# Cross-attention in a decoder kernel: transposing the probabilities on VectorE in 32x32 blocks, and weighting the values in sixteen small tiles of TensorE

## The chip, the cores and the metric

The kernel runs on one core of one Trainium2 chip. The metric is the device time of one execution in microseconds (us). Engines are named as in the profile: PE is TensorE (PEld its weight loads), DVE VectorE, ACT ScalarE, POOL GpSimd, SP SyncE, which issues most DMAs here.

## The reference

One decoder layer over x of 4 batches, 2048 positions, 512 features: causal self-attention, cross-attention onto 154 context rows with 16 heads of 32 features, and a mixture of 8 small experts, each with a residual and a layer norm. The change touches the cross-attention alone, which is, cut:

```python
v = (values @ Wv.T).reshape(N, -1, 16, 32)
k = (keys @ Wk.T).reshape(N, -1, 16, 32)
q = (query @ Wq.T).reshape(N, Sq, 16, 32)
scores = jnp.einsum('nqhd,nkhd->nhqk', q, k)
scores = jnp.where(mask == 0, jnp.float32(NEG), scores)
attn = jax.nn.softmax(scores / jnp.sqrt(jnp.float32(32)), axis=-1)
out = jnp.einsum('nhqk,nkhd->nqhd', attn, v).reshape(N, Sq, 512)
return out @ Wo.T
```

## The kernel before, in words

Two programs follow each other. `attention_part` makes the context's keys and values and the self-attention, tile by tile, and stores its rows in DRAM. `post_part` does the rest in 16 groups of 4 tiles of 128 rows.

`post_part` is software-pipelined by hand. The string `SCHEDULE` holds eight rows of steps, `PLANS` keeps of it what a pass over a group needs, and every engine walks the same list and runs its own part of each step in order; semaphores tie the engines together. A pass of the loop (kind `QAMF`, 13 of the 16 groups) works on four groups at once: the queries of one (`q`), the attention of the one before (`a`), output product, layer norm and gate of the next (`m`), and the mixture of the oldest (`f`). The kinds `Q`, `QAW`, `QAM` ahead of the loop and `AMF`, `MF`, `F` behind it are the same rows with steps left out.

The attention of a group has eight steps (0 to 7), one for 2 of the 4 tiles and 4 of the 16 heads, that is 8 pairs of tile and head. A step n goes through these stages, spread over three rows of `SCHEDULE`:

- `scores.n`: PE writes 8 score blocks of 128x154 into the four PSUM banks `scores` (L1073, 32 rows of the array each). DVE adds the mask, takes the row maximum and writes `probs[n % 2]` (L1253), and makes the exponent's shift (L1256).
- `exps.n`: ACT takes 8 exponentials of 128x154 with their sums (L1173), in two halves.
- `norm.n`: DVE takes the reciprocals of the sums (L1262), POOL multiplies the probabilities by them in three pieces (L974, L976).
- `pT.n.0` to `pT.n.2`: PE transposes the normalised probabilities, 4 blocks of 128x128 each for the first 128 keys of a head, and 2 for the 26 keys that are left (L1083, L1087), into the PSUM ring `trp` of two banks; ACT copies each of the three results to `pT` (L1163, L1166).
- `pv.c`, after every second step: PE weights the values of four heads, 4 products of 32 output columns (`vm`, L1098) and one for the remaining keys (`vr`, L1100), into the ring `mmp`.
- `oT.c`: ACT and DVE split the result into a high and a low part (L1178, L1267).

The other steps that the text speaks of: `x1T`, `x2T`, `hT` are transposes on PE (L1040) whose results ACT and DVE split (L1147, L1234); `xq` makes queries, `wo` the output product, `gate` the gate, `yv` and `yw` the mixture, twelve (or seven) PE products of 512 columns each; `wa` adds the residual on DVE (L1275, L1277); `ranks` and `weigh` are DVE's part of the routing; `qe` and `ye` are copies on ACT.

Of the kernel before, what the change touches and what calls it, by code (L numbers as in the profile page):

```python
# [109 lines left out]
def attention_part(nc, xT, rest, ident, ready, ctx, fold, x_rows, xT_tiles, wqk_d, wvT_d, slope_d, x1_d):  # L110
# [80 lines left out]
    with ExitStack() as scope:  # L191
# [12 lines left out]
        with ExitStack() as early:  # L204
# [131 lines left out]
        def _(pool):  # L336


            pool.memset(ctx_vr[:], 0.0).then_inc(c_preset, 1)
# [210 lines left out]
        def _(dve):  # L550
# [10 lines left out]
            dve.tensor_scalar(mask_row[:], mask_in[:], 0, NEG, ALU.is_equal, ALU.mult).then_inc(c_mask_made, 1)  # L561
            dve.wait_ge(c_preset, 1)
            for b in range(B):
                dve.wait_ge(c_v_full, b + 1)

                dve.tensor_copy(ctx_vm[:, b, :], bank[b][:])
                src = bank[4 + b][0:CREM, :].rearrange("p (c r d) -> p c r d", c=C, r=4)
                for r in range(4):
                    last = dve.tensor_copy(ctx_vr[32 * r:32 * r + CREM, b, :, r * DH:(r + 1) * DH], src[:, :, r, :])
                last.then_inc(c_v_kept, 1)  # L570
# [70 lines left out]
def post_part(nc, ident, ready, wg_d, x1_d, kT_d, vm_d, vr_d, mask_d, bg_d, alpha_d, gain_d, shift_d, out_d):  # L641
# [4 lines left out]
    TR = T * P  # L646

# [17 lines left out]
        pT.0.0 pT.0.1 xq.3 norm.1 qe.3 ranks pT.0.2 scores.2 x1T.0 wo.0 gate_exp exps.2.0 wa.0 wo.1 exps.2.1 wa.1 split.0  # L665
        pT.1.0 pT.1.1 wo.2 norm.2 weigh x1T.1 pT.1.2 x2.0 scores.3 x1T.2 wa.2 wo.3 x2.1 exps.3.0 pv.0 wa.3 exps.3.1 oT.0
        pT.2.0 pT.2.1 yv.0 norm.3 hT.0 pT.2.2 x2.2 scores.4 x1T.3 yw.0 ye.0 xq.0 x2.3 exps.4.0 qe.0 exps.4.1 split.1
        pT.3.0 pT.3.1 yv.1 norm.4 ys.0 hT.1 pT.3.2 scores.5 x2T.0 yw.1 ye.1 y.0 pv.1 exps.5.0 exps.5.1 oT.1
        pT.4.0 pT.4.1 yv.2 norm.5 ys.1 hT.2 pT.4.2 scores.6 x2T.1 yw.2 ye.2 y.1 gate.0 exps.6.0 ga.0 exps.6.1
        pT.5.0 pT.5.1 yv.3 norm.6 ys.2 hT.3 pT.5.2 scores.7 x2T.2 yw.3 ye.3 y.2 pv.2 exps.7.0 exps.7.1 oT.2 split.2  # L670
        pT.6.0 pT.6.1 gate.1 norm.7 ys.3 x2T.3 ga.1 pT.6.2 scores.0 xq.1 qe.1 y.3 gate.2 exps.0.0 ga.2 exps.0.1 split.3
        pT.7.0 pT.7.1 gate.3 norm.0 ga.3 pT.7.2 scores.1 tanh xq.2 moments exps.1.0 silu qe.2 pv.3 exps.1.1 oT.3
# [4 lines left out]
            wo.0 wa.0 wo.1 ranks wa.1 gate_exp x2.0 wo.2 wa.2 x2.1 wo.3 wa.3 x2.2 weigh x2.3 yv.0 hT.0 yw.0 ye.0 x2T.0 yv.1 ys.0  # L677
# [21 lines left out]
    TRANSPOSES = ("x1T", "pT", "x2T", "hT")  # L699
    SPLIT = ("x1T", "x2T", "hT")  # L700
    PRODUCTS = ("xq", "pv", "wo", "gate", "yv")
# [28 lines left out]
    with ExitStack() as scope:  # L730
# [74 lines left out]
        scores = scope.enter_context(nc.psum_tensor("p_scores", [P, 4, 512], F32))  # L805
        trp = [scope.enter_context(nc.psum_tensor(f"p_trp{i}", [P, 512], F32)) for i in range(2)]
# [73 lines left out]
        def _(sp):  # L880
# [13 lines left out]
            def load_keys(g):  # L894
                b = g // (NT // T)
                sp.dma_start(mask_row[:], mask_d[bass.ds(b, 1)].broadcast_to([P, CTX])).then_inc(keys_in, 16)
# [3 lines left out]
            def load_values(g):  # L900
                b = g // (NT // T)
                sp.dma_start(vm[:], vm_d[bass.ds(b, 1)].rearrange("a p n -> p (a n)")).then_inc(values_in, 16)
                sp.dma_start(vr[:].rearrange("p c n -> p (c n)"), vr_d[bass.ds(b, 1)].rearrange("a p n -> p (a n)")) \
                  .then_inc(values_in, 16)

            def body(a, first=False, more=2):
                if not first:
                    for t in range(T):
                        sp.wait_ge(mo_a_ready, (a - 1) * T + t + 1)
                        if t < 2:  # L910
                            load_residual(a - 1, t + 2)
                        else:
                            load_residual(a, t - 2)
                if more > 0:
                    sp.wait_ge(s_out, a * NH + NH)
                    load_keys(a + 1)
                if more > 1:
                    sp.wait_ge(s_full, a * NH + NH + 1)
                    load_x1(a + 2)
                if more > 0:  # L920
                    sp.wait_ge(oT_ready, a * C + C)
                    load_values(a + 1)
# [10 lines left out]
            body(0, first=True)  # L933
            with sp.Fori(0, G - 3) as i:
                body(i + 1)
            body(G - 2, more=1)
            body(G - 1, more=0)
            for t in range(T - 2):
                sp.wait_ge(mo_a_ready, (G - 1) * T + t + 1)
                load_residual(G - 1, t + 2)  # L940

        @block.gpsimd
        def _(pool):
# [4 lines left out]
            pool.memset(probs_end[0][:], 0.0).then_inc(constants, 1)  # L948
            pool.memset(probs_end[1][:], 0.0).then_inc(constants, 1)
            pool.memset(eps[:], EPS).then_inc(constants, 1)  # L950
            pool.memset(minus_one[:], -1.0).then_inc(constants, 1)
            pool.wait_ge(constants, 8)
# [4 lines left out]
            pool.wait_ge(constants, 11)  # L957
# [526 lines left out]
```

## Time and profile before

| what | value |
|---|---|
| median of 3 runs | 2807.65 us (2803.19 to 2808.95) |
| profiled execution, its own time | 2808.98 us |
| its span in the trace | 2807.5 us |
| PE busy over the span | 2558.5 us (91%) |
| DVE, ACT, POOL busy | 1367.5, 1199.2, 780.9 us |
| stretch of `post_part`, from its first instruction on PE | from 1309 us of the span to its end |

A busy PE is not PE at its peak: its products are pipelined and their ends are modelled. The averages mix two programs; `attention_part` fills the span up to 1309 us, and the change is to the second one.

### The profile page before, as it was taken

The numbers are of one execution on the slowest core, as the hardware profiler recorded it, in microseconds if no ns is written. First come the engines' busy times: TensorE is split into PE (matmuls) and PEld (weight loads), VectorE is DVE, ScalarE is ACT, GpSimd is POOL, SyncE is SP. The second block draws the span as 40 slices with busy tenths as digits, with TensorE's granted clock in tenths as the row PEclk, the third lists the DMA queues.
The fourth block names the chain that finished last, engine by engine and source line by source line (L and its number), as shares of the span: only waits on it lengthen the run. The fifth ranks groups of instructions, "written<-read, shape, count | busy, mean of one in ns | idle before, by whom it ended". The sixth has DMA issues, their size and how long they took to land.

```text
span 2807.5 us, 45866 instructions
## 1 busy us (share of the span) xinstructions
PE 2558.5 (91%) x14248; PEld 2014.1 (72%) x14248; DVE 1367.5 (49%) x4703; ACT 1199.2 (43%) x3491; POOL 780.9 (28%) x1205
## 2 busy tenths in 40 slices
PE   8999999999999999996579899898998999988986
PEld 4778888887888888885356676666666666766665
DVE  1433344333433343333346666666666666666654
ACT  1321232212321232122666566655666666666641
POOL 2110011100110011001234544345444454434542
PEclk9999999999999999998799999999999999999988
DMA  3210021001210111004001111111111111111100
GB/s 138 100 44 31 23 65 57 30 23 44 71 38 23 34 65 42 27 23 134 20 24 48 55 48 46 40 45 55 45 49 31 54 55 44 51 40 45 40 23 30
DMA packets 59860, 133.43 MB, mean 48 GB/s; under 512 B 7586, under 2 KB 10787, under 8 KB 59684
## 3 DMA queue, kind: packets, MB, share of 16 engines
q1 hardware_dynamic: 43172, 77.01, 8.9%
q0 software_dynamic: 16512, 54.38, 5.5%
q8 instruction: 72, 1.18, 0.2%
q14 instruction: 104, 0.85, 0.1%
HBM read 93.78 MB, written 37.59 MB: 47 GB/s over the span
## 4 chain that ended last, share of the span: by engine, by line
PE 22%; DVE 13%; ACT 11%; issue 6%; POOL 1%; DMA 0%; DVEq 0%; SPq 0%; ACTq 0%; POOLq 0%
ACT post_probs L1173 7%; PE p_mmp L55 5%; PE p_mmp L56 5%; PE p_mmp L57 5%; DVE post_probs L1253 4%; PE p_trp L1040 2%; PE p_trp L1083 2%; PE p_scores L1073 2%; DVE post_oT_lo L1267 1%; DVE post_x1T_lo L1234 1%; ACT post_oT_hi L1178 1%; DVE post_hT_lo L1234 1%; DVE post_stats L1360 1%; ACT post_y L1197 1%; PE p_mmp L1100 1%
## 5 line engine op out<-in xcount | busy, mean ns | idle before, releaser
L1173 ACT ACTIVATE post_probs<-post_probs,post_shift 128x154 f32<-128x154 f32 x1024 | 420.2, 415 | 133.5 <-DVE post_shift L1256 121.1
L974 POOL TENSOR_TENSOR post_probs<-post_probs,post_inv_sum 128x512 f32<-128x512 f32 x256 | 261.4, 1040 | 395.9 <-DVE post_inv_sum L1262 395.7
L537 ACT ACTIVATE attn_pT_hi<-a_trp 128x512 fp32r<-128x512 f32 (+3 forms) x160 | 85.1, 533 | 548.9 <-PE a_trp L464 548.9
L1253 DVE CUSTOM_DVE_ANT_0 post_probs<-p_scores,post_mask_row 128x154 f32<-128x154 f32 x1024 | 253.5, 313 | 43.3 <-PE p_scores L1073 37.4
L55 PE MATMUL scores<-attn_xT_hi,attn_qT_lo 128*128 128x512 f32 (+3 forms) x640 | 229.6, 359 | 7.4 <-issue 4.8
L57 PE MATMUL scores<-attn_xT_hi,attn_qT_hi 128*128 128x512 f32 (+3 forms) x640 | 230.0, 359 | 0.0
L56 PE MATMUL scores<-attn_xT_lo,attn_qT_hi 128*128 128x512 f32 (+3 forms) x640 | 229.6, 359 | 0.0
L55 PE MATMUL a_mmp<-attn_v_hi,attn_pT_lo 128*128 128x512 f32 x544 | 222.6, 409 | 1.8 <-DVE attn_pT_lo L604 1.8
L57 PE MATMUL a_mmp<-attn_v_hi,attn_pT_hi 128*128 128x512 f32 x544 | 213.3, 392 | 0.0
L56 PE MATMUL a_mmp<-attn_v_lo,attn_pT_hi 128*128 128x512 f32 x544 | 212.2, 390 | 0.0
L612 DVE CUSTOM_DVE_ANT_0 attn_probs<-scores,attn_alibi 128x512 f32<-128x512 f32 (+3 forms) x160 | 97.9, 612 | 225.1 <-PE scores L57 219.5
L1173 ACT ACTIVATION_READ_ACCUMULATOR post_probs<-post_probs,post_shift 128x1 f32 x1024 | 195.0, 190 | 0.0
L1083 PEld LDWEIGHTS p_trp<-ident,post_probs 128*128 128x128 f32 x1024 | 121.2, 143 | 91.8 <-issue 82.9
L1083 PE MATMUL p_trp<-ident,post_probs 128*128 128x128 f32 x1024 | 139.2, 277 | 49.0 <-DVE post_x1T_lo L1234 45.8
L387 POOL DMA_DIRECT2D x<-attn_res x64 | 37.5, 586 | 470.5 <-DVE attn_res L634 452.1
L604 DVE TENSOR_TENSOR attn_pT_lo<-a_trp,attn_pT_hi 128x512 fp32r<-128x512 f32 (+3 forms) x160 | 97.0, 607 | 127.9 <-ACT attn_pT_hi L537 126.8
L1040 PE MATMUL p_trp<-ident,post_x 128*128 128x128 f32 x512 | 87.5, 298 | 67.9 <-DVE post_x1T_lo L1234 33.3
L382 POOL TENSOR_TENSOR attn_spread<-attn_moments,attn_eps 128x1 f32<-128x1 f32 x64 | 11.9, 187 | 462.0 <-DVE attn_moments L629 462.0
L55 PEld LDWEIGHTS scores<-attn_xT_hi,attn_qT_lo 128*128 128x128 f32 x640 | 120.7, 189 | 25.8 <-issue 8.4
L1163 ACT ACTIVATE post_pT<-p_trp 128x512 f32<-128x512 f32 x256 | 136.4, 586 | 2.4 <-PE p_trp L1083 2.4
L56 PEld LDWEIGHTS scores<-attn_xT_lo,attn_qT_hi 128*128 128x128 f32 x640 | 120.8, 189 | 17.4
L57 PEld LDWEIGHTS scores<-attn_xT_hi,attn_qT_hi 128*128 128x128 f32 x640 | 120.9, 189 | 15.6
(224 smaller groups left out, 6319.1 us busy)
## 6 DMA issues: line engine op xcount, KB each, us to landing
attn_x_in<-xT_tiles_in SPq DMA_DIRECT2D x64, 256.0 KB, 2.7
attn_res<-x_rows_in POOLq DMA_DIRECT2D x64, 256.0 KB, 2.9
x<-attn_res POOLq DMA_DIRECT2D x64, 256.0 KB, 2.4
post_x<-x SPq DMA_DIRECT2D x16, 1024.0 KB, 5.3
post_x_res<-x SPq DMA_DIRECT2D x64, 256.0 KB, 2.6
result<-post_y POOLq DMA_DIRECT2D x64, 256.0 KB, 2.4
post_kT<-ctx_kT SPq DMA_DIRECT2D x16, 308.0 KB, 3.6
post_vm<-ctx_vm SPq DMA_DIRECT2D x16, 256.0 KB, 3.0
```

The source lines that it names most:

```text
L55: pe.matmul(out, ll, rh, start=start, stop=False, skip_group_check=skip)
L56: pe.matmul(out, lh, rl, start=False, stop=False, skip_group_check=skip)
L57: return pe.matmul(out, lh, rh, start=False, stop=stop, skip_group_check=skip)
L537: act.activation(pT[m % 2][0][:, 0:w], trp[bank_of("tr", kind, key)][:, 0:w], ACT.Copy) \
L604: dve.tensor_tensor(pT_lo[:, 0:w], trp[k][:, 0:w], pT_hi[:, 0:w].bitcast(F32), ALU.subtract).then_inc(tr_free[k], 1)
L612: dve.tensor_tensor_reduce(probs[i % 2][:, start:start + w], scores[k][:, 0:w], bias[:, at:at + w], 1.0, CUT, ALU.add, ALU.max, chunk_max[ ...
L974: pool.tensor_tensor(main, main, inverse[:, first:first + 4].broadcast_to([P, 4, P]), ALU.mult).then_inc(probs_ready, 1)
L1040: last = pe.transpose(out[:, c * P:(c + 1) * P], src[:, c * P:(c + 1) * P], ident[:])
L1083: last = pe.transpose(out[:, r * P:(r + 1) * P], probs[at % 2][:, 4 * k + r, 0:P], ident[:])
L1163: act.activation(pT[:, 0:4, t * P:(t + 1) * P], trp[k][:].rearrange("p (r n) -> p r n", r=4), ACT.Copy).then_inc(tr_free[k], 1)
L1173: act.activation(head, head, ACT.Exp, bias=shift[:, at % 2, j:j + 1], scale=float(DH) ** -0.5, accum_out=row_sum[:, at % 2, j:j + 1]).then ...
L1253: dve.tensor_tensor_reduce(probs[n % 2][:, j, :], scores[:, j % 4, at:at + CTX], mask_row[:], 1.0, CUT, ALU.add, ALU.max, row_max[:, j:j + ...
```

## The change: what it does

The probabilities are laid out in five blocks of 32 keys (154 keys are padded to 160; the padded keys get a mask of -3e38), as `probs[partition, step % 4, block, pair, 32]`, with four buffers in place of two. POOL still normalises them, in three pieces (step `tp`). Then DVE transposes each 32x32 block in place, in two instructions per step of 512 and 768 columns (step `tb`, behind the next step's scores). PE's transposes and ACT's copies of them (`pT`) are gone.

`pv` is now 80 products per group of four heads: 5 key blocks times 4 quarters of the partitions times 4 heads, each with 32 rows and 32 columns of the array and 128 columns of probabilities. Its results no longer go to `mmp` but into the last 128 columns of the four `scores` banks. So a `pv` waits until DVE has read the scores that are there, and the next `scores` waits until `oT` has read out the result (`out_ready`). The values are loaded four times over, once for each quarter of the partitions. SP's loads are now steps of the schedule (`values`, `res`, `keys`, `rows`).

```diff
@@ SCHEDULE (row 2 of eight, and row 5)
-        pT.2.0 pT.2.1 yv.0 norm.3 hT.0 pT.2.2 x2.2 scores.4 x1T.3 yw.0 ye.0 xq.0 x2.3 exps.4.0 qe.0 exps.4.1 split.1
+        tp.3 res.1 yv.0 hT.0 x2.2 scores.4 tb.3 x1T.3 yw.0 ye.0 xq.0 x2.3 exps.4.0 qe.0 exps.4.1 split.1
...
-        pT.5.0 pT.5.1 yv.3 norm.6 ys.2 hT.3 pT.5.2 scores.7 x2T.2 yw.3 ye.3 y.2 pv.2 exps.7.0 exps.7.1 oT.2 split.2
+        tp.6 yv.3 ys.2 hT.3 scores.7 tb.6 x2T.2 yw.3 ye.3 y.2 pv.2 exps.7.0 exps.7.1 oT.2 split.2
@@ buffers
-        probs = [sb(f"probs{i}", [P, HALF, CTX]) for i in range(2)]
-
-        probs_end = [sb(f"probs_end{i}", [P, HALF, 32]) for i in range(2)]
-        pT = sb("pT", [P, 5, TR])
+        probs = sb("probs", [P, 4, BLOCKS, HALF, Q])
...
+        attended = scores[:, :, OUT:OUT + P].rearrange("p a (t s) -> p a t s", t=T)
@@ POOL
-                    if what == "norm":
+                    if what == "tp":
                         g = q if t == 0 else a
...
+                        sums = inv_sum[:, t % 2, :].unsqueeze(1).unsqueeze(3)
+                        for part in (slice(0, 2), slice(2, 4), slice(4, 5)):
+                            blocks = probs[:, t % 4, part]
+                            over = [P, part.stop - part.start, HALF, Q]
+                            pool.tensor_tensor(blocks, blocks, sums.broadcast_to(over), ALU.mult) \
+                                .then_inc(probs_ready, 1)
@@ PE, scores
                         pe.wait_ge(s_out, g * NH + at)
-
+                        if at < 2 and a is not None:
+                            pe.wait_ge(out_ready, a * C + C - 1)
+                        elif at >= 4 or (at >= 2 and kind != "QAW"):
+                            pe.wait_ge(out_ready, a * C + at // 2 - 1)
@@ PE, pv
+                        pe.wait_ge(turned, a * (2 * NH) + 4 * at + 4)
+                        if at < C - 1 or q is None:
+                            pe.wait_ge(s_out, a * NH + min(2 * at + 4, NH))
+                        else:
+                            pe.wait_ge(s_out, q * NH + 2)
...
+                        steps = slice(2 * (at % 2), 2 * (at % 2) + 2)
+                        for j in range(BLOCKS):
+                            for quarter in range(4):
+                                rows = slice(Q * quarter, Q * quarter + Q)
+                                for r in range(4):
+                                    h = 4 * at + r
+                                    last = pe.matmul(scores[r * DH:(r + 1) * DH, quarter, OUT:OUT + P],
+                                                     v[rows, j, h * DH:(h + 1) * DH],
+                                                     probs[rows, steps, j, 2 * r:2 * r + 2, :],
+                                                     start=(j == 0), stop=(j == BLOCKS - 1), skip_group_check=True)
+                        last.then_inc(out_full, 1)
@@ DVE
+                def turn_step(n):
+                    g = q if n == 0 else a
+                    for part in (slice(0, 2), slice(2, 5)):
+                        dve.wait_ge(probs_ready, g * (3 * NH) + 3 * n + (1 if part.stop == 2 else 3))
+                        blocks = probs[:, n % 4, part].rearrange("p b j n -> p (b j n)")
+                        dve.transpose(blocks, blocks).then_inc(turned, 1)
```

On PE, in row 5 of the loop's body, from the last product of `yw.3` over `pv.2` to the next row. Before (`post_vm` and `post_vr` are the values, `post_pT` the transposed probabilities):

```order
L1133 MATMUL p_mmp<-post_w_hi,post_hT_hi 128x512
L1029 REGISTER_ALU
L1098 MATMUL p_mmp<-post_pT,post_vm 32x512 x4
L1100 MATMUL p_mmp<-post_pT,post_vr 128x512
L1079 REGISTER_ALU
L1083 MATMUL p_trp<-ident,post_probs 128x128 x4
L1079 REGISTER_ALU
L1024 REGISTER_ALU
L1083 MATMUL p_trp<-ident,post_probs 128x128 x4
```

And in the changed kernel, at the same place:

```order
L1129 MATMUL p_mmp<-post_w_hi,post_hT_hi 128x512
L1081 REGISTER_ALU
L1083 REGISTER_ALU
L1093 MATMUL p_scores<-post_probs,post_v 32x128 x80
L1027 REGISTER_ALU
L58 MATMUL p_mmp<-post_wg_hi,post_x2T_lo 128x328
L59 MATMUL p_mmp<-post_wg_lo,post_x2T_hi 128x328
```

Five products of 512 columns became 80 of 128 columns, and the eight transposes behind them are gone, so the gate's product follows at once.

On DVE, in row 0 of the loop's body, behind the eight mask passes of `scores.2` (the same holds in every row). Before:

```order
L1253 ISA post_row_max 128x1
L1255 REGISTER_ALU
L1256 TENSOR_SCALAR post_shift<-post_row_max 128x8
L861 ISA
L1234 TENSOR_TENSOR post_x1T_lo<-p_trp,post_x1T_hi 128x4x128
```

In the changed kernel:

```order
L1243 ISA post_row_max 128x1
L1245 REGISTER_ALU
L1246 TENSOR_SCALAR post_shift<-post_row_max 128x8
L1257 ISA
L1259 STREAM_TRANSPOSE post_probs<-post_probs 128x512
L1257 REGISTER_ALU
L1259 STREAM_TRANSPOSE post_probs<-post_probs 128x768
L863 ISA
L1221 TENSOR_TENSOR post_x1T_lo<-p_trp,post_x1T_hi 128x4x128
```

Two block transposes, each behind a wait for POOL, now stand between the shift and the subtraction that frees `x1T.0`'s bank.

## Rows read from the trace of the kernel before

**Rows 1.** Busy time of the engines in two stretches of `post_part`, with PE's granted clock

```profile
core 0: us, PE busy (x) PEld busy (x) DVE busy (x) ACT busy (x) POOL busy (x), PEclk, DMA share, GB/s
1309.00:1420.00 111.00, 68.84 (x406) 46.43 (x407) 39.92 (x210) 62.62 (x220) 23.47 (x29) 0.78 0.14 43
1515.00:2640.00 1125.00, 1022.29 (x6597) 774.05 (x6596) 708.47 (x2879) 704.94 (x2343) 514.64 (x730) 0.98 0.15 46
```

**Rows 2.** Timeline of DVE, one pass of the loop: the shift that ends each step's scores

```profile
2031.36 0.17 DVE L1256 TENSOR_SCALAR post_shift<-post_row_max 128x8 f32<-128x8 f32 x1
...
2054.98 0.17 DVE L1256 TENSOR_SCALAR post_shift<-post_row_max 128x8 f32<-128x8 f32 x1
...
2066.17 0.17 DVE L1256 TENSOR_SCALAR post_shift<-post_row_max 128x8 f32<-128x8 f32 x1
...
2075.56 0.17 DVE L1256 TENSOR_SCALAR post_shift<-post_row_max 128x8 f32<-128x8 f32 x1
...
2084.87 0.17 DVE L1256 TENSOR_SCALAR post_shift<-post_row_max 128x8 f32<-128x8 f32 x1
...
2095.80 0.17 DVE L1256 TENSOR_SCALAR post_shift<-post_row_max 128x8 f32<-128x8 f32 x1
...
2119.81 0.17 DVE L1256 TENSOR_SCALAR post_shift<-post_row_max 128x8 f32<-128x8 f32 x1
```

**Rows 3.** Timeline of PE, rows 3 and 4 of the schedule: scores, then `pv.1`, `pT.4`

```profile
2063.11 0.81 PE L1073 MATMUL p_scores<-post_kT,post_qT 32*128 32x154 f32 x16
...
2066.23 1.07 PE L1098 MATMUL p_mmp<-post_pT,post_vm 128*32 128x512 f32 x8
2067.23 1.12 PE L1100 MATMUL p_mmp<-post_pT,post_vr 128*128 128x512 f32 x2
2068.19 1.04 PE L1083 MATMUL p_trp<-ident,post_probs 128*128 128x128 f32 x8
2068.98 0.48 PE L55 MATMUL p_mmp<-post_wv_hi,post_x2T_lo 128*128 128x512 f32 x1
```

**Rows 4.** Timeline of PE's weight loads: those of `pv.0`

```profile
2045.66 0.16 PEld L1098 LDWEIGHTS p_mmp<-post_pT,post_vm 128*32 128x32 f32 x8 [0.37 <-issue]
```

**Rows 5.** Groups of instructions, 1560 to 2630 us: busy, mean ns | idle before

```profile
L974 POOL TENSOR_TENSOR post_probs<-post_probs,post_inv_sum 128x512 f32<-128x512 f32 x196 | 200.1, 1040 | 256.2 <-DVE post_inv_sum L1262 256.2
...
L976 POOL TENSOR_TENSOR post_probs_end<-post_probs,post_inv_sum 128x208 f32<-128x208 f32 x98 | 64.1, 654 | 0.0
...
L1098 PEld LDWEIGHTS p_mmp<-post_pT,post_vm 128*32 128x32 f32 x392 | 7.7, 108 | 17.9 <-issue 15.4 <-DVE post_x L1275 2.5
L1360 DVE BATCH_NORM_STATS2 post_stats<-post_y 128x6 f32<-128x512 f32 x49 | 34.0, 694 | 0.7
...
L1335 DVE SCALAR_TENSOR_TENSOR post_hid<-post_hid,post_gate 128x1024 f32<-128x1024 f32 x12 | 14.6, 1218 | 0.0
```

**Rows 6.** Timeline of DVE, rows 1 and 2: its idle time, in brackets

```profile
2045.77 0.69 DVE L1275 TENSOR_TENSOR post_x<-p_mmp,post_x_res 128x512 f32<-128x512 f32 x1 [0.74 <-PE p_mmp L57]
...
2048.45 0.69 DVE L1267 TENSOR_TENSOR post_oT_lo<-p_mmp,post_oT_hi 128x512 fp32r<-128x512 f32 x1 [0.93 <-ACT post_oT_hi L1178]
...
2052.34 0.43 DVE L1234 TENSOR_TENSOR post_hT_lo<-p_trp,post_hT_hi 128x256 fp32r<-128x256 f32 x1 [2.84 <-ACT post_hT_hi L1147]
```

**Rows 7.** Timeline of PE, rows 1 and 2: its idle time, and the pace behind it

```profile
2032.31 0.63 PE L1083 MATMUL p_trp<-ident,post_probs 128*128 128x128 f32 x4 [3.64 <-DVE post_x1T_lo L1234]
...
2040.70 1.07 PE L1040 MATMUL p_trp<-ident,post_x 128*128 128x128 f32 x4 [3.43 <-DVE post_x1T_lo L1234]
...
2055.90 0.49 PE L55 MATMUL p_mmp<-post_x1T_hi,post_wq_lo 128*128 128x512 f32 x1 [0.79 <-DVE post_x1T_lo L1234]
```

**Rows 8.** Timelines of PE and DVE in `QAW`: a row without `pv`'s readout

```profile
1383.46 0.17 DVE L1256 TENSOR_SCALAR post_shift<-post_row_max 128x8 f32<-128x8 f32 x1
...
1391.90 0.17 DVE L1256 TENSOR_SCALAR post_shift<-post_row_max 128x8 f32<-128x8 f32 x1
...
1387.66 0.66 PE L1087 MATMUL p_trp<-ident,post_probs_end 128*128 128x128 f32 x2 [3.77 <-ACT post_pT L1163]
```

More of the change, by code:

```diff
@@ L33 @@
 CREM = CTX - P
+Q = 32
+KEYS = 160
+BLOCKS = KEYS // Q
 HEADS, DH = 16, 32
@@ L566, in _ @@
                 dve.tensor_copy(ctx_vm[:, b, :], bank[b][:])
[L567 to L570, printed above, removed]
+                dve.tensor_copy(ctx_ve[0:CREM, b, :], bank[4 + b][0:CREM, :]).then_inc(c_v_kept, 1)
             dve.wait_ge(c_k_kept, 8)
@@ L901, in load_values, with body @@
                 b = g // (NT // T)
[L902 to L922, printed above, removed]
+                for a in range(4):
+                    sp.dma_start(v[Q * a:Q * a + Q], v_d[bass.ds(b, 1)].rearrange("a (j k) n -> k (a j) n", k=Q)) \
+                      .then_inc(values_in, 16)
+            def body(kind, q, a, m, f, i, more=True):
+                for what, *numbers in PLANS[kind]:
+                    at = numbers[0] if numbers else 0
+                    if what == "res":
+                        sp.wait_ge(mo_a_ready, m * T + at + 1)
+                        if at < 2:
+                            load_residual(m, at + 2)
+                        elif a is not None:
+                            load_residual(a, at - 2)
+                    elif what == "keys" and q is not None:
+                        sp.wait_ge(s_out, a * NH + NH)
+                        load_keys(q)
+                    elif what == "rows" and q is not None and more:
+                        sp.wait_ge(s_full, q * NH + 1)
+                        load_x1(q + 1)
+                    elif what == "values" and kind != "QAW":
+                        sp.wait_ge(out_ready, a * C)
+                        load_values(a)
             load_x1(0)
@@ L932, in _ @@
             load_residual(0, 1)
[L933 to L940, printed above, removed]
+            body("Q", 0, None, None, None, 0)
+            body("QAW", 1, 0, None, None, 0)
+            body("QAM", 2, 1, 0, None, 0)
+            with sp.Fori(0, G - 4) as i:
+                body("QAMF", i + 3, i + 2, i + 1, i, i)
+            body("QAMF", G - 1, G - 2, G - 3, G - 4, G - 4, more=False)
+            body("AMF", None, G - 1, G - 2, G - 3, 0)
+            body("MF", None, None, G - 1, G - 2, 0)
         @block.gpsimd
@@ L1072, in body @@
                                 rows = slice(32 * r, 32 * r + 32)
-                                last = pe.matmul(scores[:, r, t2 * CTX:(t2 + 1) * CTX],
+                                last = pe.matmul(scores[:, r, t2 * KEYS:(t2 + 1) * KEYS],
                                                  qT[rows, c, t * P:(t + 1) * P], kT[rows, c, :],
@@ L1076, in body @@
                         last.then_inc(s_full, 1)
-                    elif what == "pT":
-                        k = part[0]
-                        pe.wait_ge(probs_ready, a * (3 * NH) + (3 * at + k + 1))
-                        out = tr_bank(what, at, k)
-                        if k < 2:
-                            for r in range(4):
-                                last = pe.transpose(out[:, r * P:(r + 1) * P], probs[at % 2][:, 4 * k + r, 0:P], ident[:])
-                        else:
-                            ends = probs_end[at % 2][:].rearrange("p j n -> p (j n)")
-                            for t2 in range(2):
-                                last = pe.transpose(out[:, t2 * P:(t2 + 1) * P], ends[:, t2 * P:(t2 + 1) * P], ident[:])
-                        last.then_inc(tr_full, 1)
@@ L1089, in body @@
                     elif what == "pv":
                         if at == 0:
-                            pe.wait_ge(values_in, 32 * (a + 1))
-                        turned = dict(bank_use("tr", kind, i, "pT", 2 * at + 1, k) for k in range(3))
-                        for k, n in turned.items():
-                            pe.wait_ge(tr_free[k], n + 1)
-                        out = mm_bank(what, at)
-                        for r in range(4):
-                            h = 4 * at + r
-                            pe.matmul(out[r * DH:(r + 1) * DH, :], vm[:, h * DH:(h + 1) * DH], pT[:, r, :],
-                                      start=True, stop=False, skip_group_check=True)
@@ L1100, in body @@
-                        pe.matmul(out[:], vr[:, at, :], pT[:, 4, :], start=False, stop=True, skip_group_check=True) \
-                          .then_inc(mm_full, 1)
+                            pe.wait_ge(values_in, 64 * (a + 1))
+                        pe.wait_ge(turned, a * (2 * NH) + 4 * at + 4)
[3 more added lines that the diff above has]
+                            pe.wait_ge(s_out, q * NH + 2)
@@ L1435, in build @@
                        a["slope"], x1)
-        post_part(nc, ident, ready, fold["gate_wT_d"], x1, kT, vm, vr, mask, fold["gate_b_d"], a["alpha"], a["gains"], a["shifts"], a["out"])
+        post_part(nc, ident, ready, fold["gate_wT_d"], x1, kT, v, mask, fold["gate_b_d"], a["alpha"], a["gains"], a["shifts"], a["out"])
 def kernel(**inputs):
```

131 lines of the change are left out of this document (58 added, 73 removed), and 6 rows, old and new, of the table STAGE.

## The prediction, made before the changed kernel ran

> **What bounds the kernel now.** I read the busy time by stretch first. In the loop (1515 to 2640 us) PE works 1022 of 1125 us at a granted clock of 0.98, DVE 708, ACT 705 and POOL 515 [rows 1]. PE is the nearest bound, but it also waits, and the question is where. So I took DVE's shifts, one for each step, as milestones of a pass [rows 2]. They part a pass of 88.45 us (2031.36 to 2119.81) into six stretches: a, step 2 to 4, 23.62; b, 4 to 5, 11.19; c, 5 to 6, 9.39; d, 6 to 7, 9.31; e, 7 to 0, 10.93; f, 0 to the next pass's 2, 24.01. In c and d PE goes from product to product without a gap, as around `pv.1` [rows 3]: there a shorter PE is a shorter pass. In a, PE stands 3.64 and 3.43 us behind `x1T`'s subtraction on DVE, and in b 0.79 [rows 7]. DVE itself waits in a for 0.74 us on PE and 0.93 and 2.84 on ACT [rows 6]: a and b are chains through three engines, on which a saving of PE comes through only in part. In `QAW`, ahead of the loop, PE works only 69 of 111 us [rows 1], and waits 3.77 us for ACT's copy of transposed probabilities in a row of 8.44 us, 1383.46 to 1391.90 [rows 8].
>
> **What goes.** Each `pv` takes 1.96 us of PE (2066.23 to 2068.19), and each step's first eight transposes 0.79 (2068.19 to 2068.98) [rows 3]. The two of `pT.n.2` run 0.66 as shown in `QAW` [rows 8], but in a train they add what two of the eight do, 0.2 to 0.3; I take 0.3, so 1.1 us a step. ACT loses its three copies a step.
>
> **What comes on PE.** `pv` becomes 80 products, and the trace runs each f32 product as two passes (four products are x8 [rows 3]): 160 passes of 128 columns. The old products show the pace of four 32-column strips side by side: two rounds of 512 columns in 1.00 us (66.23 to 67.23), so 0.125 us for 128 columns. If all sixteen tiles run at once, that is 10 rounds, 1.25 us; eight at once 2.5; four at once 40 rounds, 5.0. Eight loads of `pv.0` start within 0.16 less one's 0.108 us, 7 ns apart [rows 4, 5], and 160 such steps take 1.2 us, so the feeding need not be slower. The nearest other row of many small tiles is `scores`, 16 passes in 0.81 us with four strips, 51 ns each [rows 3], which makes 8.1 us for 160; but its passes are longer (154 columns) and only four strips stand beside one another. I take 2.2 us, between sixteen and eight at once: the old four strips lose nothing by standing side by side, but 160 loads at 7 ns (1.2 us) and as many products would have to be fed in the same time to reach 1.25. The ends are 1.2 and 8.1. So `pv` on PE costs +0.24 us, and a step's transposes bring -1.1.
>
> TensorEngine Tiling (Array Packing), section Instruction Overhead, in the Trainium skill says that a matmul has about 60 cycles of overhead and that a small dimension should not be cut further, and TensorE: Matmul & The Clock Gate (Back-to-back issue gap) puts the floor at about 25 ns. By the skill's figure 160 passes are an estimated 4.0 us; the 7 ns between the loads on neighbouring strips speak against it where the strips differ, though they are loads and not products.
>
> **What comes on DVE.** Two in-place block transposes a step, of 512 and 768 columns. Before has none. The nearest rows read and write SBUF in f32: 0.694 us at 512 columns (L1360) and 1.218 at 1024 (L1335) [rows 5]; straight between them 768 columns take 0.96, so 1.65 us a step, taken as 1.6. Nothing excludes that a column takes two cycles in a transpose: 3.2 is the upper end; the lower is 1.6. Behind the turn stand, on DVE, the subtraction that frees `x1T`'s or `x2T`'s bank, and PE behind that; the turn's own wait is for POOL, whose first piece (1040 ns, as L974) ends while DVE still makes the next step's masks. POOL's last piece grows from 208 to 256 elements: by 654 ns for 208 [rows 5] some 0.8, so 2.9 us a step in place of 2.7; it lies under PE's products and the masks. If that cover is gone, it is 0.15 us a step.
>
> **What moves at no price.** The exponentials and masks go over 160 columns in place of 154; at the four per cent more columns these are under 0.1 us a step, in a chain that is not the last one in c and d. The values' four loads in place of two are issued at row 0 and wanted at `pv.0` near the end of row 1, some 14 us later (2031.36 to 2045.66 [rows 2, 4]). The new wait of `scores` for `oT`: `oT.0` is read out at 2049.14 (2048.45 + 0.69), 3.9 us ahead of DVE's next milestone's masks (2054.98 less 2.0) [rows 2, 6]; it holds back only if ACT comes 3 us later. `attention_part` is not touched.
>
> **The sum, by stretch.** c: one step's transposes -1.1, `pv.1` +0.24; of the -0.86 I take -0.5, since DVE gains 1.6 of work in a row of 9. d, without `pv`: -1.1. e, with `pv.2`: -0.86, taken -0.7. b: the turn stands ahead of the subtraction for which PE waits: +1.6 - 1.1 = +0.5. a holds two steps and `pv.0`: PE's work falls by 2.2 - 0.24 = 2.0, DVE's grows by 3.2. If DVE's waits of 0.74, 0.93 and 2.84 take the turns, -2.0 comes through; if both turns are on the path, +1.2. I take -1.1, since the idle time (4.5) is more than the turns. f is as long, but its rows also carry the routing's work on DVE: between -2.0 and +1.2 I take +0.3. A pass: -1.1 + 0.5 - 0.5 - 1.1 - 0.7 + 0.3 = -2.6. The attention of 15 groups runs in such passes (13 of the loop, about one each in `QAM` and `AMF`): -39. In `QAW` the 3.77 us wait for copies ends; exponentials still pace the row, so 2.3 of it is taken (ends 0 and 3.77), four times: -9. Together -48 against the profiled execution's 2808.98: **2761**; the median of the runs is 1.3 lower, which changes nothing here.
>
> **The rivals.** *`pv` is slow.* If a pass costs 25 ns of PE, `pv` takes 4.0 us, 1.8 more than in the sum; all of it counts in c and e, half in a and f: +5.4 a pass, so +2.8 in place of -2.6, and 15 x 2.8 - 9 = +33: **2842**. With four at a time (5.0 us) it is 2887. It decides from 3.3 us for a `pv`, where 3 x 1.07 uses up the pass's 2.6 and `QAW`'s 9/15. For it: 51 ns a pass in `scores`; against it: these are bound by their 154 columns on four strips. It is this rival that the skill's rule names. *The turn is slow.* At 3.2 us a step, 1.6 more for eight steps, half of it hidden, adds 6.4: pass +3.8, **2857**; it decides from 2.4 us a step. Against it: 694 and 1218 ns are what plain DVE work costs here. *The gain is eaten.* DVE and ACT pace the steps (PE's waits in a, and DVE's 2.84), or PE, idle more often, is granted less: after 3.43 us idle four transposes took 1.07 us, though after 3.64 us 0.63 [rows 7]. In `QAW`, with PE busy 62%, the granted clock is 0.78, in the loop 0.98 [rows 1]. A loop at 0.95 would cost 3% of PE's 80 us a pass, 2.4, and leave **2800**, to 2815 without `QAW`'s gain. *More gain.* With sixteen at once `pv` is 0.95 shorter than taken; c and e keep 1.9 of it, a and f 0.5: pass -5.0, **2725**.
>
> **How the numbers follow.** Chances: forecast 0.42 (its own range 2735 to 2790), more gain 0.10, gain eaten 0.18, slow `pv` 0.20, slow turn 0.10. The range of eight in ten goes from 2715, below the more-gain case, to 2870, above the slow turn and the 4.0 us `pv`; the 5.0 us `pv` and worse are left out. A measurement of this kernel tells about 0.2%, 5.6 us, from no change. Faster by more: forecast and more gain 0.52, and a third of the eaten gain, 0.58. Within: 0.08. Slower: both slow cases and the rest, 0.34.
>
> **What would show it.** In the profile after: a `pv` on PE (x160) of about 2.2 us (4.0 and more: slow); a step's two transposes at 0.69 and 0.96 us; stretches c and d between the shifts near 8.9 and 8.2, a near 22.5; PE without a wait ahead of `scores` for `oT`; a granted clock of 0.96 or more in the loop; `QAW`'s rows near 6.1. The prediction fails if PE waits for DVE at the turns in every row, which would show as idle time on PE with DVE's subtractions as releaser in c and d, where there is none now.

## The result, and the profile after

The changed kernel takes 2830.7 us (median of four runs, 2827.16 to 2832.64), the kernel before 2808.3 in the same set: a ratio of 1.008, 95% interval 1.0061 to 1.0099. It is slower by 22 us, where 47 less were forecast. The time lies in the stated range, on the wrong side.

Busy time by stretch after, with PE's granted clock, as in [rows 1]:

```profile
core 0: us, PE busy (x) PEld busy (x) DVE busy (x) ACT busy (x) POOL busy (x), PEclk, DMA share, GB/s
1309.00:1420.00 111.00, 63.35 (x924) 47.40 (x925) 54.41 (x229) 52.28 (x195) 25.32 (x29) 0.62 0.19 53
1515.00:2640.00 1125.00, 943.57 (x13087) 751.59 (x13085) 833.26 (x3025) 566.82 (x1997) 508.05 (x716) 0.93 0.20 56
```

PE and ACT have less to do, as intended (PE 1022 to 944 us, ACT 705 to 567), DVE more (708 to 833). The time did not follow PE. The shifts on DVE, one pass, as in [rows 2]:

```profile
2045.19 0.17 DVE L1246 TENSOR_SCALAR post_shift<-post_row_max 128x8 f32<-128x8 f32 x1
...
2067.76 0.17 DVE L1246 TENSOR_SCALAR post_shift<-post_row_max 128x8 f32<-128x8 f32 x1
...
2080.85 0.17 DVE L1246 TENSOR_SCALAR post_shift<-post_row_max 128x8 f32<-128x8 f32 x1
...
2089.84 0.17 DVE L1246 TENSOR_SCALAR post_shift<-post_row_max 128x8 f32<-128x8 f32 x1
...
2097.70 0.52 DVE L1246 TENSOR_SCALAR post_shift<-post_row_max 128x8 f32<-128x8 f32 x1
...
2107.76 0.17 DVE L1246 TENSOR_SCALAR post_shift<-post_row_max 128x8 f32<-128x8 f32 x1
...
2136.08 0.17 DVE L1246 TENSOR_SCALAR post_shift<-post_row_max 128x8 f32<-128x8 f32 x1
```

One pass varies, so the table has the means of the same stretches over twelve passes of the loop, for this kernel and for the experiments (us, from the shifts of each trace). A turn is a step's two block transposes (`tb`):

| kernel | a | b | c | d | e | f | pass | ratio to before |
|---|---|---|---|---|---|---|---|---|
| before | 22.71 | 11.19 | 9.39 | 9.30 | 10.93 | 24.30 | 87.81 | 1 |
| changed | 22.84 | 12.64 | 8.99 | 7.87 | 10.10 | 27.38 | 89.81 | 1.008 |
| predicted step | -1.1 | +0.5 | -0.5 | -1.1 | -0.7 | +0.3 | -2.6 | |
| measured step | +0.13 | +1.45 | -0.40 | -1.43 | -0.83 | +3.08 | +2.00 | |
| values later (e1) | 23.77 | 12.71 | 8.99 | 7.87 | 10.11 | 25.41 | 88.85 | 1.0013 |
| turns behind (e2) | 23.01 | 10.07 | 10.12 | 7.92 | 11.52 | 27.28 | 89.91 | 1.0103 |
| both (e3) | 24.49 | 10.07 | 10.12 | 7.92 | 11.52 | 24.58 | 88.70 | 1.0035 |
| `pv` of one block (e4) | 23.87 | 13.02 | 8.67 | 7.92 | 10.07 | 27.17 | 90.71 | 1.0066 |
| values later, one turn (e5) | 23.63 | 10.08 | 8.99 | 7.87 | 10.11 | 25.31 | 85.99 | 0.9879 |
| e5 and a copy moved (e6) | 23.23 | 10.07 | 8.99 | 7.87 | 10.11 | 24.78 | 85.05 | 0.9873 |
| e5 and one block (e7) | 23.73 | 10.07 | 8.66 | 7.92 | 10.07 | 24.92 | 85.38 | 0.9837 |

Where PE goes from product to product (c, d, e) the gain came as forecast. It was lost in f and b, and a gave nothing.

**The two new operations** cost what was forecast. PE around `pv.1`, as [rows 3], and the turns' groups (mean ns behind the busy us):

```profile
2081.16 2.31 PE L1093 MATMUL p_scores<-post_probs,post_v 32*32 32x128 f32 x160 [0.41 <-DVE post_shift L1246]
2083.40 0.51 PE L58 MATMUL p_mmp<-post_wv_hi,post_x2T_lo 128*128 128x512 f32 x1
```

```profile
L1259 DVE STREAM_TRANSPOSE post_probs<-post_probs 128x768 f32<-128x768 f32 x96 | 89.8, 935 | 0.0
...
L1259 DVE STREAM_TRANSPOSE post_probs<-post_probs 128x512 f32<-128x512 f32 x95 | 67.4, 710 | 0.0
```

A `pv` holds PE from 2081.16 to 2083.40, 2.24 us (2.2 forecast), so 14 ns a pass; a turn is 0.71 and 0.94 us (0.69 and 0.96 forecast). What PE waited for in twelve passes of the loop, us in total, times, longest ("issue": for nothing that the profile shows):

```profile
PE p_scores L1093 <- DVE post_shift L1246: 49.8, 45, 3.3
PE p_mmp L58 <- issue: 44.8, 12, 4.0
PE p_mmp L58 <- DVE post_x1T_lo L1221: 33.1, 12, 2.8
PE p_mmp L58 <- DVE post_x L1269: 32.6, 20, 3.7
PE p_scores L1074 <- DMA post_kT<-ctx_kT: 14.1, 12, 1.5
```

Two of the new lines look like the cause: 12 times "issue" at a pass's start, 3.7 us each, and `pv` behind the shift, because it writes into the banks that DVE is still reading. They are not what the change lost: in e5, which is faster than the kernel before, both are still there, with 45.0 and 65.5 us, and e4 takes the first away and gains nothing.

**In f, DVE stands still inside the routing's work.** Its timeline at the start of the pass; the idle time ahead of an instruction in brackets:

```profile
2124.32 0.20 DVE L1252 RECIPROCAL post_inv_sum<-post_row_sum 128x8 f32<-128x8 f32 x1 [2.30 <-issue]
...
2124.70 1.04 DVE L1308 TENSOR_TENSOR post_both<-post_both,post_gains 128x64 f32<-128x64 f32 x1
2130.65 0.23 DVE L1310 TENSOR_TENSOR post_both<-post_both,post_shifts 128x64 f32<-128x64 f32 x1 [4.92 <-issue]
```

Between two instructions of `ranks`, 4.92 us pass in which DVE waits for nothing that the profile shows, and the masks of `scores.2` are queued behind. It is so in every pass, for 2.4 to 4.9 us. DVE's waits for "issue" around the loop's branch, in twelve passes, before:

```profile
DVE post_inv_sum L1262 <- issue: 41.0, 12, 4.0
```

and in the changed kernel, where a second one has come to the first:

```profile
DVE post_both L1310 <- issue: 42.9, 12, 4.9
DVE post_inv_sum L1252 <- issue: 27.8, 12, 2.4
```

The DMA queues from 2122.9 to 2128.3 us, ahead of the gap and into it (packets, MB, share of 16 engines), and the loads issued there:

```profile
q1 hardware_dynamic: 600, 1.13, 94.4%
q8 instruction: 1, 0.02, 1.4%
...
post_v<-ctx_v SPq DMA_DIRECT2D x3, 320.0 KB, 6.3
```

The values' loads fill all sixteen engines to 94%. Queue q14, which carries instructions too, has no packet in this stretch; in the 0.8 us behind it there is one:

```profile
q14 instruction: 1, 0.01, 4.8%
```

So an instruction packet comes through late, beside 1.31 MB of values. The packets' times in the traces say how late: the second packet of q14 behind the loop's branch follows the first by 4.6 us on the mean of twelve passes, and by 2.7 in the kernel before. That q14 is DVE's and that DVE waits for this packet is inferred: the queue's 103 packets stay when PE's own fetches go (e4), and in each of the twelve passes DVE goes on 1.65 to 1.76 us after the late packet has landed.

**In b, the turn stands ahead of `x1T.3`'s subtraction**:

```profile
2067.76 0.17 DVE L1246 TENSOR_SCALAR post_shift<-post_row_max 128x8 f32<-128x8 f32 x1
2067.86 1.57 DVE L1259 STREAM_TRANSPOSE post_probs<-post_probs 128x512 f32<-128x512 f32 x2
2069.35 0.65 DVE L1221 TENSOR_TENSOR post_x1T_lo<-p_trp,post_x1T_hi 128x512 fp32r<-128x512 f32 x1
```

PE waits 2.76 us for it (0.79 in [rows 7]). Behind that wait, PE's granted clock by stretch, the columns as above; first after, then e5:

```profile
2067.00:2071.00 4.00, 1.24 (x6) 0.81 (x5) 2.97 (x10) 3.06 (x10) 0.59 (x2) 1.00 0.02 4
2071.10:2074.40 3.30, 3.30 (x9) 2.62 (x8) 0.00 (x0) 0.00 (x0) 0.00 (x0) 0.50 0.00 0
2074.50:2078.00 3.50, 3.50 (x24) 2.76 (x26) 0.76 (x2) 2.53 (x10) 0.49 (x1) 1.00 0.00 0
```

```profile
2039.70:2042.50 2.80, 2.79 (x12) 2.31 (x13) 1.43 (x2) 2.08 (x9) 0.00 (x0) 1.00 0.00 0
```

After 2.76 us of idle time the queries' products soon run at half clock, 1.2 GHz, for 3.3 us; in e5, where PE waits 1.30 us, the same twelve products run at 2.4 GHz in 2.8 us. In the changed kernel they take from 2070.06 to 2074.50, 4.4 us, 1.5 more. Not every pass is like this one: PE waits some 2.76 us in all twelve, but in five of them the clock stays at its upper level, as here, one pass earlier:

```profile
1979.70:1982.70 3.00, 2.90 (x12) 2.37 (x13) 0.05 (x1) 0.71 (x4) 0.00 (x0) 1.00 0.00 0
```

b takes 11.5 us in these five passes and 13.1 to 14.3 in the other seven. So the clock adds 1.1 us to b's mean of 12.64; without it, b is 0.35 above the kernel before. In e5 the clock stays up here in all twelve passes.

### The profile page after: what moved, and what is told of

Same layout as the page of the kernel before. It is cut to its first block, busy times and chain, and to the rows that moved or that the text cites. A ratio compares the mean times of both kernels' runs of the same rounds, so it can differ in the third digit from the quotient of the medians.

```text
span 2827.5 us, 61612 instructions
## 1 busy us (share of the span) xinstructions
PE 2484.8 (88%) x22568; PEld 2009.6 (71%) x22568; DVE 1546.7 (55%) x4947; ACT 1039.1 (37%) x3107; POOL 794.2 (28%) x1205
## 3 DMA queue, kind: packets, MB, share of 16 engines
q1 hardware_dynamic: 49828, 89.84, 11.2%
## 4 chain that ended last, share of the span: by engine, by line
PE 20%; DVE 16%; issue 8%; ACT 5%; DMA 3%; POOL 1%; DVEq 0%; SPq 0%; ACTq 0%; POOLq 0%
DVE post_probs L1243 6%; PE p_mmp L58 5%; PE p_mmp L59 4%; PE p_mmp L60 4%; ACT post_probs L1159 3%; PE p_scores L1074 3%; PE p_scores L1093 2%; DMA post_kT<-ctx_kT 2%; DVE post_probs L1259 2%; PE p_trp L1038 1%; DVE post_x1T_lo L1221 1%; DVE post_x L1269 1%; DVE post_stats L1271 1%; DVE post_square L1281 1%; DVE post_shift L1246 1%
## 5 line engine op out<-in xcount | busy, mean ns | idle before, releaser
L1159 ACT ACTIVATE post_probs<-post_probs,post_shift 128x160 f32<-128x160 f32 x1024 | 424.3, 415 | 182.3 <-DVE post_shift L1246 168.3
L974 POOL TENSOR_TENSOR post_probs<-post_probs,post_inv_sum 128x512 f32<-128x512 f32 (+1 forms) x384 | 350.1, 936 | 295.8 <-DVE post_inv_sum L1252 295.5
L1243 DVE CUSTOM_DVE_ANT_0 post_probs<-p_scores,post_mask_row 128x160 f32<-128x160 f32 x1024 | 260.4, 320 | 29.9 <-PE p_scores L1074 20.8
L1093 PE MATMUL p_scores<-post_probs,post_v 32*32 32x128 f32 x10240 | 160.1, 298 | 94.9 <-DVE post_shift L1246 66.4
L1093 PEld LDWEIGHTS p_scores<-post_probs,post_v 32*32 32x32 f32 x10240 | 134.0, 107 | 128.0 <-issue 121.1
L58 PE MATMUL p_mmp<-post_x1T_hi,post_wq_lo 128*128 128x512 f32 x256 | 127.2, 497 | 89.3 <-issue 52.0
L1259 DVE STREAM_TRANSPOSE post_probs<-post_probs 128x512 f32<-128x512 f32 (+1 forms) x256 | 201.1, 823 | 0.0
L58 PE MATMUL p_mmp<-post_wo_hi,post_oT_lo 128*128 128x512 f32 x256 | 112.6, 440 | 41.7 <-DVE post_x L1269 38.6
L58 PEld LDWEIGHTS p_mmp<-post_x1T_hi,post_wq_lo 128*128 128x128 f32 x256 | 59.0, 231 | 117.9 <-issue 62.9
L1074 PE MATMUL p_scores<-post_kT,post_qT 32*128 32x160 f32 x2048 | 114.1, 331 | 31.8 <-DMA post_kT<-ctx_kT 14.1
```

What stands on the lines that cost most here:

```text
L58: pe.matmul(out, ll, rh, start=start, stop=False, skip_group_check=skip)
L974: pool.tensor_tensor(blocks, blocks, sums.broadcast_to(over), ALU.mult) \
L1074: last = pe.matmul(scores[:, r, t2 * KEYS:(t2 + 1) * KEYS], qT[rows, c, t * P:(t + 1) * P], kT[rows, c, :], start=True, stop=True, skip_gr ...
L1093: last = pe.matmul(scores[r * DH:(r + 1) * DH, quarter, OUT:OUT + P], v[rows, j, h * DH:(h + 1) * DH], probs[rows, steps, j, 2 * r:2 * r + ...
L1159: act.activation(head, head, ACT.Exp, bias=shift[:, at % 2, jj:jj + 1], scale=float(DH) ** -0.5, accum_out=row_sum[:, at % 2, jj:jj + 1]). ...
L1243: dve.tensor_tensor_reduce(probs[:, n % 4, :, 2 * r + t2, :], kept, masks, 1.0, CUT, ALU.add, ALU.max, row_max[:, 2 * r + t2:2 * r + t2 + ...
```

## The experiments

Each is compared with the kernel before, run on the same chip.

**e1, the values later.** `values` moves from row 0 to row 1, with a wait for the third step's shift:

```diff
+        tp.2 values wo.2 res.0 weigh ...
 elif what == "values" and kind != "QAW":
     sp.wait_ge(out_ready, a * C)
+    sp.wait_ge(s_out, a * NH + 3)
```

> The four loads of the values wait for the third step's shift and so start some 12 us later, still ahead of pv.0; nothing else is changed. Theory 1 (the loads, 1.31 MB from 2123 to 2132 us of the span, hold up the instruction fetch of DVE, which stands 4.9 us inside the routing's work): the gap in ranks falls to the 1 to 2 us that the kernel before has, stretch f falls from 27.4 to about 24.5 us, and the time by about 3 x 13 = 40 us, to 0.994 of before. Theory 2 (what costs is PE's own longer program, fetched anew in each pass, and the lower clock behind its gap): f stays at 27, 1.008.

Measured: 1.0013 (0.9996 to 1.0029), f 25.41. DVE's waits in `ranks` for "issue" fall from 42.9 us to

```profile
DVE post_both L1311 <- issue: 5.3, 5, 1.1
```

The gap is gone, and 2 of f's 3 us with it. a gives 0.9 of that back, so the pass is 1.0 us shorter, where theory 1 had 3. What a gives back is the clock, in its second half, shift 3 to 4: the passes with a granted clock of 1.00 there take 9.83 us in both kernels, those at 0.72, in e1 alone, some 12.0; the mean clock there is 0.96 in the changed kernel and 0.83 in e1.

**e2, the turns behind the row's other DVE work**; **e3**, both edits:

```diff
-        tp.3 res.1 yv.0 hT.0 x2.2 scores.4 tb.3 x1T.3 ... split.1
+        tp.3 res.1 yv.0 hT.0 x2.2 scores.4 x1T.3 ... split.1 tb.3     (so in all eight rows)
```

> Each row's two block transposes stand at the row's end on DVE in place of right behind the mask passes; nothing else is changed. Theory 1 (the turn's place ahead of x1T's subtraction and of the residual addition makes PE wait 2.8 and 3.1 us, and the clock falls behind these waits): stretch b falls from 12.6 to 10.7 us, a from 22.8 to about 21, the time by 3.5 x 15 = 50 us, to 0.990. Theory 2 (DVE has too much work wherever the turn stands): a and b stay within 0.5 us, 1.005 to 1.010.

> Both edits at once. If the two costs are separate they add: f, b and a all fall, 0.976 to 0.98 of before. If one hides the other (the same wait of PE seen twice), no better than the better one of the two alone.

Measured: e2 1.0103 (1.0078 to 1.0127), e3 1.0035 (1.0024 to 1.0046). b falls to 10.07, below what was expected, but c and e rise by 1.1 and 1.4: there a turn at the row's end stands behind `oT`'s readout and ahead of the next row's work, where it had been hidden. The 50 us of theory 1 did not come. Moving all turns is as bad as moving none; the place decides, row by row. The edits' effects do add: e1 is 0.993 of the changed kernel, e3 0.993 of e2.

**e4, PE relieved**: `pv` takes one of five key blocks, so the output lacks the other keys:

```diff
-                        for j in range(BLOCKS):
+                        for j in range(1):
```

> pv takes the first of the five key blocks alone: 16 products in place of 80, so that PE's loop is as short as before (some 1,100 instructions in place of 2,131) and each pv takes 0.5 us in place of 2.24. Theory 1 (PE's gap of 3.7 us at the start of each pass is the fetch of its longer program): no fetches of PE's program inside the loop, the gap is gone, and f falls by 4 us and more, 0.965 to 0.975. Theory 2 (the gap is a wait for something else): the gap stays, and only pv's own time comes off where PE sets the pace (c and e by 1.7 us each): 0.99.

Measured: 1.0066 (1.004 to 1.0092), not to be told from the changed kernel. The first two rows are PE's waits, the third is DVE's:

```profile
PE p_mmp L58 <- DVE post_x L1269: 134.7, 24, 10.8
...
PE p_mmp L58 <- issue: 3.3, 12, 0.3
```

```profile
DVE post_both L1310 <- issue: 50.4, 12, 5.9
```

PE's gap is gone (44.8 to 3.3 us): it was the fetch of its program. The changed kernel's page has 208 packets of 16 KB on the instruction queue q8, before's and this one's 72. The Trainium skill (Runtime: NRT & Kernel Launch, Instruction fetch mechanics) gives PE an instruction memory of 128 KiB in 16 KiB blocks of 256 instructions and warns of a stall at a branch; the trace agrees, at some 2,130 instructions for a pass, where 2,048 fit by that page, against 1,125 before. But PE only waits longer for DVE instead: f is 27.17, DVE's gap 50.4 / 12 = 4.2 us. So neither the fetch nor `pv`'s time sets the pass, and the time came out as neither theory had it.

**e5, one turn in its place** (with e1's later values), **e6**, in which ACT also copies `xq.1`'s queries later, and **e7**, e5 with one key block in `pv`:

```diff
-        tp.3 res.1 yv.0 hT.0 x2.2 scores.4 tb.3 x1T.3 yw.0 ...
+        tp.3 res.1 yv.0 hT.0 x2.2 scores.4 x1T.3 tb.3 yw.0 ...
# e6 as well
-        ... xq.1 qe.1 y.3 gate.2 exps.0.0 ga.2 exps.0.1 split.3
+        ... xq.1 y.3 gate.2 exps.0.0 qe.1 ga.2 exps.0.1 split.3
```

> The values load later, as in the first run, and of the turns only the one of step 3 is moved, behind x1T.3's subtraction. Theory 1 (a single turn stands where PE waits, and the moves of the others cost what that one gained): b 10.1 us as with all turns behind, c 9.0 and e 10.1 as in the changed kernel, a 23.8: a pass 2.6 us shorter than with the later values alone, 34 us in all, 0.989 of before. Theory 2 (the time that b loses comes back in c or a): a pass shorter by less than 1 us, 0.997 or more.

> As the run beside it, and ACT copies xq.1's queries behind the first half of the exponentials of step 0, not ahead of them. Theory 1 (the step from shift 0 to shift 1 takes 1.6 us more than before because these exponentials wait for xq.1's copy): 0 to 1 falls from 9.2 to about 7.7 us, the time by another 20 us, 0.982. Theory 2 (DVE's reciprocal and gate work set that step): 9.2 stays, the same time as the run beside it.

> As the first run of this call, with pv cut to one of five key blocks (16 products), so that PE's loop is not fetched in a pass. With DVE's fetch out of the way, PE's own gap of 3.8 us at the pass's start should now count. Theory 1: f falls by 2 to 3.5 us below the 25.4 of the first run, and the time by 30 us or more. Theory 2 (DVE and ACT set the pass by themselves, PE has slack everywhere): f within 0.7 us, the time within 10 us.

Measured: e5 0.9879 (0.9861 to 0.9896), a 34 us gain over the kernel before; b 10.08, c and e untouched, the expectation's numbers. e6 0.9873 (0.9855 to 0.9892): f 0.5 us shorter, not 1.5, and no difference from e5 that can be measured; `xq.1`'s copy was a part of that step at most. e7 0.9837 (0.9822 to 0.9852): with four fifths of `pv` and PE's fetch left out, f falls by 0.4 us and the time by 11 us: near what its second theory allowed, far from the first's 30. PE has slack. Its granted clock in the loop is the lower one, 0.92 against 0.94 in e5.

**e8 and e9, the collision put into the kernel before**: three further loads of 256 KB of values, into a tile that nobody reads; in e9 each into 32 partitions, four rows each:

```diff
+                for k in range(3):
+                    sp.dma_start(spare[:, k, :], vm_d[...]).then_inc(values_in, 16)          # e8
+                    sp.dma_start(spare[32 * k:32 * k + 32], vm_d[...] as 32 x 4 rows) ...    # e9
```

> The kernel before with three further loads of the values (1.28 MB in place of 0.51 MB a group) at the same place, into a tile that nobody reads; all else as before. Theory 1 (the loads alone hold up DVE's instruction fetch): DVE's work in ranks stands 4 to 5 us, f rises from 24.3 to 27 or more, the time by 30 to 40 us, 1.011 to 1.014. Theory 2 (it takes PE's own fetch beside them): the gap stays at 1 to 2 us and the time within 0.3%.

> The kernel before with three further loads of 256 KB at the values' place, as in the run with more values, but each into 32 partitions of 4 rows, as the changed kernel loads its strips (there 5 rows), in place of 128 partitions of one row; the bytes are the same. Theory 1 (the strips' shape makes the loads long and holds up DVE's instruction fetch): DVE stands 3 to 5 us in ranks in place of 0.9, f rises from 24.3 to 27, 1.010. Theory 2 (it is the bytes and the moment): as that run, f 25.4 and 1.004.

Measured: e8 1.0043 (1.0029 to 1.0058), f 25.43; e9 1.0122 (1.0105 to 1.0139), f 27.57. DVE's gap in `ranks`, which the kernel before does not have, first e8, then e9:

```profile
DVE post_s_max L1322 <- issue: 11.1, 9, 1.4
```

```profile
DVE post_s_max L1323 <- issue: 37.3, 12, 3.5
```

Loads alone, with PE's program as short as ever, stop DVE in the routing's work and lengthen f by up to 3.3 us, what the change did. e8's effect was under half of what its theory 1 expected; e9's was what its theory 1 had, and a little more. The packets of q14 show the difference: the second behind the branch follows the first by 4.3 us on the mean in e8 and by 6.3 in e9.

**e10, e11, e12, the shape of the loads.** e10 takes five pieces of 128 partitions, each block's 32 rows read four times over; e11 does so in e6; e12 stores the values four times in DRAM, with 20 stores ahead of the self-attention, and loads them in one piece of 128 partitions.

```diff
-                    sp.dma_start(v[Q * a:Q * a + Q], v_d[...].rearrange("a (j k) n -> k (a j) n", k=Q))
+                    sp.dma_start(v[:, j, :], v_d[..., Q * j:Q * j + Q, :].broadcast_to([4, Q, D]))   # e10, e11
+                sp.dma_start(v[:], v_d[...].rearrange("a j p n -> p (a j) n"))                     # e12
```

> The changed kernel with its values loaded as five pieces of 128 partitions (each block's 32 rows four times over) in place of four strips of 32 partitions; the bytes, 1.31 MB, the place in the program and all else are as they were. Theory 1 (the strips' shape): the loads land in 4 us or less, DVE's 4.9 us gap in ranks falls to 1 to 2, f from 27.4 to 25.4, the time as with the later values, 1.001. Theory 2 (the bytes and the moment): the gap stays over 3 us, 1.006 to 1.009.

> The version with later values, one turn moved and xq.1's copy moved, with the values loaded in five pieces of 128 partitions. If the loads no longer meet anything that matters there, as both theories have it once they are late: the same time, 0.985 to 0.989 of before.

> The changed kernel with the values stored four times over in DRAM (20 small stores ahead of the self-attention in place of 2), so that one load of 128 partitions, 1.31 MB, replaces the four strips of 32 partitions, at the same place and over all DMA engines. Theory 1 (the strips are slow, and DVE's instruction fetch waits out what is left of them): the load ends in 4 us or so in place of 7.2, DVE's gap in ranks falls from 4.9 to 1.5 to 2.5 us, f from 27.4 to 25.5 to 26, the time by 15 to 25 us. Theory 2 (any 1.31 MB at this moment do it): the gap stays at 4 and more, f at 27, the time within 0.3% of the changed kernel's.

Measured: e10 1.0088 (1.0067 to 1.0109), f 28.06; e11 1.0149 (1.0131 to 1.0168), where a rises from 23.2 to 28.8; e12 1.0113 (1.0093 to 1.0133), f 27.56, its first shift 7 us later than the changed kernel's for the stores. e10's loads from 2112 to 2135 us and DVE's gap in it, then PE's wait in e11, then DVE's gap in e12:

```profile
q1 hardware_dynamic: 660, 1.31, 15.5%
```

```profile
DVE post_both L1310 <- issue: 50.0, 12, 4.7
```

```profile
PE p_scores L1094 <- DMA post_v<-ctx_v: 82.7, 12, 7.3
```

```profile
DVE post_both L1312 <- issue: 42.6, 12, 3.8
```

e10's gap is no shorter, 4.2 us a pass, as theory 2 had it. But its pieces do not test the shape alone: they take 16 us, at some 100 GB/s, where the strips take 7, mostly at over 200. The Trainium skill (DMA: Bandwidth & Descriptors, Rules for kernel authors) says that a leading broadcast of four copies confines a load to at most four engines; the low share agrees. So DVE's gap does not need all sixteen engines full: in e10 q14's second packet follows the first by 5.7 us, while the engines' share is about 0.2. In e11 the late loads then arrive after `pv.0` wants them, and the best version becomes the slowest. e12, wide and on all engines, leaves DVE's gap as it was (42.6 us in all against 42.9): the strips' shape is not the cause in the changed kernel. Why e9's strips hold up q14's packet longer than e8's wide loads do (6.3 against 4.3 us), and the changed kernel's strips no longer than e12's wide load (4.6 against 5.1), stays open.

## Why the prediction was wrong

- **f, +0.3 forecast, +3.08 measured**: the step that failed is "what moves at no price". It asked of the values' four loads only whether they land in time (they do) and not what they meet. Begun at the start of the pass, they fill the DMA engines when DVE's next instructions are due; e1 takes the gap away by moving the loads alone, and 2.0 us of f; e8 and e9 make it with loads alone. Of the other 1.1 us, 0.8 is the place of the turns in the rows around the branch: with these moved too (e3), f is 24.58, 0.3 above the kernel before, as was forecast.
- **b, +0.5 forecast, +1.45 measured**: the wait was named, 1.6 less 1.1, and came out at +0.35 in the passes at full clock. Missing was the clock: in seven of twelve passes PE's longer wait put the next products at 1.2 GHz, another 1.1 us on the mean. e5 moves that one turn and b falls by 2.6 us against e1, to 1.1 below the kernel before.
- **a, -1.1 forecast, +0.13 measured**: its first half, shift 2 to 3, rose from 11.22 to 12.74, about one turn; the second fell from 11.49 to 10.10. The idle times of [rows 6] lie in the second half alone. In the first half of the pass of [rows 2] DVE works 10.5 of 11.2 us, so the turn had next to no idle time to go into, and moving it within its row (e2) leaves this half at 12.83. a's upper end was +1.2; the value was taken too near the lower one.
- **`QAW`, -9 forecast**: the row of [rows 8] fell from 8.44 to 5.88 (6.1 forecast), but the other rows were taken as like it, and three of them got longer, by 0.6 to 1.8 us. From its first shift to its last the pass fell from 72.96 to 70.36, 2.6 us.
- **c, d, e, `pv` and the turn** were right. The slow `pv` fell: 14 ns a pass, not the 25 that the Trainium skill's back-to-back floor gives (TensorE: Matmul & The Clock Gate, Back-to-back issue gap, which has this floor for up to 64 columns); so did the slow turn. The eaten gain is the case that happened, by a collision that it did not name. (Its sums are a little off: 15 times 2.4 us above 2761 are 2797, and 2806 without `QAW`'s gain, not 2800 and 2815.) Its mean clock of 0.95 was nearly right (0.93), but a mean clock has no one price; it depends on the place. From shift 2 to 3, where DVE is busy, the changed kernel's passes take 12.73 to 12.75 us at any granted clock from 0.73 to 1.00. From shift 3 to 4 they take 9.83 at 1.00 and some 10.9 at 0.84, and b has the 11.5 to 14.3 above. e7 runs at 0.92 and is the fastest of all.

Forecast less 48, measured plus 22, a difference of 70: f, a and b are 2.8 + 1.2 + 0.95 = 5.0 us a pass, some 74 in 15 passes; `QAW` adds 6, and c, d and e are 0.4 us a pass better, -5. That is 75; the 5 us too many are not traced.

## What to carry to other kernels

A load that lands early can still cost: ask what else uses the DMA engines while it runs, the engines' own instruction packets included, above all near a loop's branch. When a step is put into an engine's queue, decide row by row what stands behind it: here one of eight places cost 2.6 us a pass, and moving all eight gained nothing. And relieve the engine that you suspect before you shorten it: with four fifths of `pv` left out, the changed kernel was no faster.

## What was not expected of the hardware

An engine can stand for 4.9 us between two instructions of straight code while 1.31 MB of data loads run; it did so with the sixteen DMA engines 94% busy, and for up to 4.7 us with loads that kept them about a fifth busy (e10). It went on 1.7 us after a late instruction packet had landed; that it waited for this packet is inferred. PE pays 3.7 us at the start of each pass to fetch a loop body of some 2,130 instructions and nothing for one of 1,125. After 2.76 us of idle time PE's clock was soon at its lower level for 3.3 us and more in seven passes of twelve, and after 1.30 us at the same place in none of twelve; the same lower clock cost up to 2.7 us a pass where PE was waited for, in b, and nothing from shift 2 to 3, where DVE was busy.
